# The last batch of a cross attention is normalised one tile later, and VectorE takes weight halves ahead of scales in the last stage

### What is the reference?

```python
x = x + xattn(layernorm(x), ctx)            # softmax(q k^T / sqrt(32)) v, then @ wo + bo
u = layernorm(x)
a = u + performer_causal(layernorm(u)) @ wo # phi(q) . cumsum(phi(k) v^T) / (phi(q) . cumsum(phi(k)))
                                            # phi(t) = relu(t) + 0.001
x = x + a + gelu(layernorm(a) @ w1 + b1) @ w2 + b2
n = layernorm(x)
h = silu(q4(n) @ q4(w_gate).T) * (q4(n) @ q4(w_up).T)
x = x + q4(h) @ q4(w_down).T                # q4: scale = max|block of 16| / 6, then round to the 4-bit grid
```

### What was edited?

In the seam between cross and self attention: VectorE no longer normalises the last batch right after the first tile's low half; it does so in the step of the third tile, after that step's first two masked products. ScalarE first copies the two banks (sums and denominators) to SBUF, ahead of the rest of its self attention work, and TensorE waits for both copies before it turns the first features. GpSimd adds the last batch's bias after the third tile's input sum, and SyncE stores the batch after loading the third tile; the last weights and the last two rows are loaded ahead of that store, and GpSimd waits for those rows only where it first uses them. In the feed-forward stage's step of the second opening: VectorE takes the low half of weight piece 10 before the second hidden product instead of the third, and the second chunk's scales and the first chunk's rounding come after the third chunk's low halves.

```diff
@@ -296 +296 @@
     for k in range(depth):
         step(Tile(B // UNROLL, k))
+
+
+def nth(s, k):
+
+    return isinstance(s.n, int) and (s.n, s.k) == (0, k)
@@ -381 +386 @@
         sp.dma_start(x_t[:, s.ring(2)], x_v[s.n][s.k]).then_inc(x_loaded[s.ring(2)], 16)
-    def sync(sp):
+    def sync(sp, store_last):
         def step(s):
             if s.exists():
                 load_tile(sp, s)
+            if nth(s, 2):
+                store_last()
             if drain(s) == 0:
                 stage.after.load_first(sp)
@@ -411 +418 @@
         pool.tensor_tensor(rstd[:, k:k + 1], st[:, k, 9:10], half[:], ALU.pow).then_inc(rstd_ready[k], 1)
-    def pool_step(pool, s, await_room=None):
+    def pool_step(pool, s, await_room=None, add_last_bias=None):
         if s.exists():
             pool.wait_ge(x_loaded[s.ring(2)], START + s.back(s.ring(2)).count(8, 16))
             await_count(pool, x1_ready, s.count(plus=-1))
             pool.tensor_tensor(xbo[s.ring(2)][:], x_t[:, s.ring(2)], rows["bo"][:], ALU.add).then_inc(xbo_ready, 1)
+            if add_last_bias and nth(s, 2):
+                add_last_bias()
             rsqrt(pool, 0, s)
             pool.wait_ge(u_ready, START + s.count(plus=1))
@@ -431 +440 @@
             rsqrt(pool, 2, e)
             pool.wait_ge(zn_ready, START + e.count(plus=1))
+            if nth(e, 0):
+                pool.wait_ge(rows_loaded, START + 80)
             pool.tensor_tensor(zs[:], zn[:], rows["s2"][:], ALU.mult).then_inc(zs_ready, 1)
             pool.wait_ge(zs_ready, START + e.count(plus=1))
             pool.tensor_tensor(z_out[:, e.ring(2)], zs[:], rows["b2"][:], ALU.add).then_inc(z_ready, 1)
-    def gpsimd(pool):
+    def gpsimd(pool, add_last_bias):
         def step(s):
             if drain(s) is not None:
                 stage.after.weights_lo(pool, drain(s))
-            pool_step(pool, s)
+            pool_step(pool, s, add_last_bias=add_last_bias)
         pipeline(nc, pool, step, 3, first=1)
@@ -455 +466 @@
         act.activation(attT[0][:], att_t[:, s.ring(2)], ACT.Copy).then_inc(attT_hi, 1)
+    def turned_hi(act, e):
+        act.wait_ge(t2, START + e.count(plus=1))
+        act.activation(yT[0][:], bank[1], ACT.Copy).then_inc(yT_hi, 1)
+
     def act_step(act, s):
         e = s.back(1)
-        if e.exists():
-            act.wait_ge(t2, START + e.count(plus=1))
-            act.activation(yT[0][:], bank[1], ACT.Copy).then_inc(yT_hi, 1)
+        if e.exists() and not nth(e, 0):
+            turned_hi(act, e)
         e = s.back(3)
         if e.exists():
@@ -547 +561 @@
         dve.tensor_tensor(yT[1][:], bank[1], yT[0][:].bitcast(F32), ALU.subtract).then_inc(yT_lo, 1)
-    def dve_step(dve, s):
+    def dve_step(dve, s, normalise_last=None):
         e = s.back(1)
-        if e.exists() and not (isinstance(e.n, int) and (e.n, e.k) == (0, 0)):
+        if e.exists() and not nth(e, 0):
             turned_lo(dve, e)
         e = s.back(3)
@@ -568 +582 @@
             mask_products(dve, e, 0)
             mask_products(dve, e, 1)
+        if normalise_last and nth(s, 2):
+            normalise_last()
         e = s.back(3)
         if e.exists():
@@ -603 +619 @@
             dve.tensor_scalar(kT[:], bank[6], eps_k, None, ALU.add).then_inc(kT_ready, 1)
-    def vector(dve):
+    def vector(dve, normalise_last):
         def step(s):
             if s.exists():
                 input_lo(dve, s)
-            dve_step(dve, s)
+            dve_step(dve, s, normalise_last)
         dve_step(dve, Tile(0, 1))
@@ -665 +681 @@
         transposes(pe, bank[6], relu_k[:], t3)
-    def tensor(pe):
+    def tensor(pe, await_banks):
         def step(s):
             e = s.back(1)
@@ -726 +742 @@
         queries(pe, Tile(0, 0))
         keys_values(pe, Tile(0, 0))
+        await_banks()
         turn_features(pe, Tile(0, 0))
         pipeline(nc, pe, step, 3, first=2)
@@ -775 +792 @@
         pairs = sc.at("x_pairs", [P, HG, 2, S], F32, 81)
         total = sc.at("x_total", [P, DC, HG, S], F32, 85)
+        last_sums, last_den = sc.at("x_last_sums", [P, D], F32, 73), sc.at("x_last_den", [P, D], F32, 75)
         more_pairs = sc.at("x_more_pairs", [P, HG, 2, S], F32, 101)
         part = sc.at("x_part", [P, HG, S], F32, 93)
@@ -877 +895 @@
                 sp.dma_start(attT[i], out_t[:]).then_inc(stored, 16)
+            def store_last():
+                store(LAST)
+                sp.wait_ge(stored, START + 16 * B)
+
             def macro(i, ahead=True):
                 load_ctx(i + 1, 1)
@@ -917 +939 @@
             late.load_weights(sp, 2)
             late.load_weights(sp, 3)
-            store(LAST)
+            late.load_weights(sp, 4)
+            sp.wait_ge(scored, START + B * NS)
             late.load_last_rows(sp)
-            late.load_weights(sp, 4)
-            sp.wait_ge(stored, START + 16 * B)
-            late.sync(sp)
+            late.sync(sp, store_last)
             late.after.sync(sp)
             late.after.after.sync(sp)
@@ -981 +1002 @@
             pool.wait_ge(late.rows_loaded, START + 48)
             late.pool_step(pool, FIRST, lambda: pool.wait_ge(scored, START + LAST * NS + (NS - DC + 1)))
-            add_bias(LAST)
-            pool.wait_ge(late.rows_loaded, START + 80)
-            late.gpsimd(pool)
+            late.gpsimd(pool, lambda: add_bias(LAST))
             late.after.gpsimd(pool)
             late.after.after.gpsimd(pool)
@@ -1071 +1090 @@
                     late.input_hi(act, SECOND)
             act.wait_ge(pv_done, START + B * NS)
+            late.turned_hi(act, FIRST)
+            act.wait_ge(den_done, START + B)
+            act.activation(last_sums[:], bank[:, 4], ACT.Copy).then_inc(den_out, 1)
+            act.activation(last_den[:], bank[:, 5], ACT.Copy).then_inc(den_out, 1)
             late.scalar(act)
             late.after.scalar(act)
@@ -1128 +1151 @@
             def normalise_last():
-                dve.wait_ge(den_done, START + B)
+                dve.wait_ge(den_out, START + LAST + 2)
                 dve.wait_ge(out_ready, START + LAST)
-                dve.reciprocal(recip[:], bank[:, 5]).then_inc(recip_ready, 1)
+                dve.reciprocal(recip[:], last_den[:]).then_inc(recip_ready, 1)
                 dve.wait_ge(recip_ready, START + B)
-                dve.tensor_tensor(recip[:], bank[:, 4], recip[:], ALU.mult).then_inc(normed, 1)
+                dve.tensor_tensor(recip[:], last_sums[:], recip[:], ALU.mult).then_inc(normed, 1)
             def macro(i):
@@ -1186 +1209 @@
                     late.normalise_input(dve, FIRST)
             late.turned_lo(dve, FIRST)
-            normalise_last()
-            late.vector(dve)
+            late.vector(dve, normalise_last)
             late.after.vector(dve)
             late.after.after.vector(dve)
@@ -1401 +1423 @@
             sum_up(NS - 2)
             sum_up(NS - 1)
-            late.tensor(pe)
+            late.tensor(pe, lambda: pe.wait_ge(den_out, START + LAST + 2))
             late.after.tensor(pe)
             late.after.after.tensor(pe)
@@ -2085 +2107 @@
     def vector(dve):
+        def hidden_scales(e, g):
+            c, m = CHUNKS[g]
+            dve.wait_ge(h_ready, START + e.count(3, g + 1))
+            await_count(dve, hq_ready, e.count(3, g - 2))
+            block_scales(dve, h[:, c:c + m], h_scales(g), m, h_chain, START + e.count(12, 4 * g))
+
         def round_hidden(e, g):
@@ -2110 +2138 @@
                 if e1.exists():
                     b = (3 * e1.k + g) % 2
-                    if opening(s) == 2 and g == 2:
+                    if opening(s) == 2 and g == 1:
                         down_lo(dve, 10)
                     if opening(s) == 1 and g == 2:
@@ -2127 +2155 @@
                     dve.tensor_tensor(hT[1][:, cols], bank[4 + b][:, 0:m], hT[0][:, cols].bitcast(F32),
                                       ALU.subtract).then_inc(hT_lo, 1)
-                if e1.exists():
-                    dve.wait_ge(h_ready, START + e1.count(3, g + 1))
-                    await_count(dve, hq_ready, e1.count(3, g - 2))
-                    block_scales(dve, h[:, cols], h_scales(g), m, h_chain, START + e1.count(12, 4 * g))
+                if e1.exists() and not (opening(s) == 2 and g == 1):
+                    if opening(s) == 2 and g == 2:
+                        hidden_scales(e1, 1)
+                        round_hidden(e1, 0)
+                    hidden_scales(e1, g)
                 if g == 0 and s.exists():
                     input_grid(dve, s)
-                if g > 0 and e1.exists():
+                if g > 0 and e1.exists() and not (opening(s) == 2 and g == 1):
                     round_hidden(e1, g - 1)
             if s.exists() and opening(s) != 1:
```

(2 more changed lines are left out.)

### Where does the old version spend its time?

One profiled execution on the slowest core, in us unless ns is written; L12 is line 12 of the kernel. 1 busy time (PEld: TensorE's weight loads), 2 busy tenths in 40 slices (PEclk: granted clock), 3 DMA queues, 4 the chain that ended last, 5 costly groups with the idle time before them and its releaser, 6 DMA issues.

```text
span 3542.4 us, 77850 instructions
## 1 busy us (share of the span) xinstructions
PE 3448.8 (97%) x32204; PEld 2690.9 (76%) x32204; DVE 1748.1 (49%) x3286; ACT 1109.2 (31%) x1280; POOL 2034.7 (57%) x1174
## 2 busy tenths in 40 slices
PE   7999999999999999999999999998999899989999
PEld 5777777777777777777777777776777788878887
DVE  5323333233332333333323333356888588789997
ACT  2233333333333333333333333351112322321111
POOL 2177877778777777787777877822444500023332
PEclk9999999999999999999999999999999999999999
DMA  3211110110110101111111011021112322410000
GB/s 122 76 40 34 37 34 28 43 42 29 34 46 25 46 28 43 34 37 34 32 39 46 28 43 34 25 76 52 48 53 79 125 98 98 131 65 25 20 22 18
DMA packets 83371, 174.64 MB, mean 49 GB/s; under 512 B 7184, under 2 KB 43152, under 8 KB 73872
## 3 DMA queue, kind: packets, MB, share of 16 engines
q1 hardware_dynamic: 82512, 168.14, 14.1%
q10 hardware_dynamic: 576, 2.10, 0.2%
HBM read 136.39 MB, written 33.82 MB: 48 GB/s over the span
## 4 chain that ended last, share of the span: by engine, by line
PE 87%; DVE 6%; issue 2%; POOL 1%; DMA 1%; ACT 1%; SPq 0%; ACTq 0%; DVEq 0%; POOLq 0%
PE a_bank L92 62%; PE a_bank L1229 7%; PE a_bank L1256 7%; PE a_bank L1244 6%; PE a_bank L1239 2%; DVE s_rden L557 1%; DVE s_am L517 1%; PE a_bank L2206 1%; DVE s_st L104 1%; POOL m_w L1618 0%; DMA m_w_raw<-in_w 0%; PE a_bank L1275 0%; POOL s_rstd L412 0%; ACT x_probsT L1014 0%; DMA m_ff_src<-in_w_ff 0%
## 5 line engine op out<-in xcount | busy, mean ns | idle before, releaser
L1089 DVE TENSOR_REDUCE x_maxima<-a_bank 128x1 f32<-128x512 f32 x960 | 593.0, 682 | 1226.4 <-PE a_bank L1229 1226.4
L92 PE MATMUL a_bank<-x_wv,x_ctx 128*128 128x512 f32 x3072 | 747.7, 397 | 2.5 <-DVE x_maxima L1083 2.5
L92 PE MATMUL a_bank<-x_ctx,x_wk 128*128 128x512 f32 x3072 | 742.3, 396 | 2.0 <-POOL x_ctx L937 2.0
L840 POOL TENSOR_TENSOR x_pairs<-x_probsT 128x1024 f32<-128x1024 f32 x240 | 572.8, 2387 | 273.1 <-ACT x_probsT L1006 273.1
L92 PEld LDWEIGHTS a_bank<-x_wv,x_ctx 128*128 128x128 f32 x3072 | 565.4, 188 | 169.0 <-DVE x_maxima L1089 27.3
L92 PEld LDWEIGHTS a_bank<-x_ctx,x_wk 128*128 128x128 f32 x3072 | 564.8, 188 | 137.9 <-issue 14.1
L1006 ACT ACTIVATE x_probsT<-a_bank 128x2048 f32<-128x2048 f32 x240 | 451.7, 1882 | 329.1 <-PE a_bank L1244 329.1
L999 ACT ACTIVATE x_v<-a_bank 128x512 f32<-128x512 f32 x256 | 152.9, 597 | 612.1 <-PE a_bank L92 612.1
L995 ACT ACTIVATE x_k<-a_bank,x_bk 128x512 f32<-128x512 f32 x256 | 176.2, 688 | 483.8 <-PE a_bank L92 483.8
L937 POOL TENSOR_TENSOR x_ctx<-x_ctx_raw,x_ctx 128x2048 fp32r<-128x2048 f32 x64 | 296.3, 4629 | 5.0
L1229 PE MATMUL a_bank<-x_k,x_q_max 32*128 32x512 f32 x2048 | 283.5, 633 | 2.5 <-DVE x_maxima L1083 2.5
(11 more groups left out here) (202 smaller groups left out, 3976.0 us busy)
## 6 DMA issues: line engine op xcount, KB each, us to landing
x_ctx_raw<-in_ctx SPq DMA_DIRECT2D x64, 1024.0 KB, 4.9
m_ff_src<-in_w_ff SPq DMA_DIRECT2D x44, 192.0 KB, 2.5
wq_ff<-m_ff_dst SPq DMA_DIRECT2D x44, 192.0 KB, 1.9
m_w_raw<-in_w SPq DMA_DIRECT2D x32, 256.0 KB, 2.8
f_w_in<-wq_ff SPq DMA_DIRECT2D x22, 256.0 KB, 3.5
q_x<-in_x SPq DMA_DIRECT2D x16, 256.0 KB, 4.1
q_all<-q_out SPq DMA_DIRECT2D x16, 256.0 KB, 2.2
x_q_max<-q_all SPq DMA_DIRECT2D x16, 256.0 KB, 5.3
```

Source lines behind the costliest of these rows:

```text
L92: mm = pe.matmul(out, lhs[a], rhs[b], start=first and n == 0, stop=last and n == 2)
L840: eng.tensor_tensor(pairs[:], probs(i, s)[:, :, 0:2], probs(i, s)[:, :, 2:4], ALU.add).then_inc(paired, 1)
L1089: dve.tensor_reduce(maxima[:, c, g * HG + j:g * HG + j + 1], banks[:, j], AX.X, ALU.max).then_inc(maxed, 1)
```

### What were the times without the change?

| | before |
|---|---|
| median of 3 runs | 3542.54 us |
| the profiled execution | 3544.18 us |
| its span | 3542.4 us |
| TensorE matmul busy (PE) | 3448.8 us, 97% of the span |
| VectorE busy (DVE) | 1748.1 us, 49% |
| GpSimd busy (POOL) | 2034.7 us, 57% |
| ScalarE busy (ACT) | 1109.2 us, 31% |
| granted TensorE clock, mean | 0.993 of full speed |

### Did it help?

Run time stayed within half a per cent, down by 0.39%.

The kernel after takes 3528.18 us (median of 6 runs, 3526.11 to 3530.60) against 3542.57 us of the kernel before (median of 6 runs, 3540.34 to 3543.53): 14.4 us less. The ratio is 0.9961, with a 95% interval of 0.9949 to 0.9972. The profiled execution's span is 3525.7 us.

A forecast was written before the change was run, and what follows sets the result against it. TensorE, busy for 97% of the span, was taken to bound the kernel, so only its waits could give time back. 11.2 - 0.5 + 3.7 = 14.4 us less gave 3528 us, with a range of 3523 to 3534.

The forecast's parts named there:

- the first wait: Seam from cross to self attention: TensorE's 11.29 us wait for the first features should go whole; 11.2 us in the sum.
- a loss to the moved normalisation: Third tile of the seam: 4.0 us of work against 2.90 us of idle VectorE; 0.5 us taken as reaching TensorE.
- the second wait: Last stage: TensorE's 7.02 us wait for a low half of the down weights nearly goes; about 3.7 us stay won.
- the forecast delay: Seam: the third tile's addition on VectorE comes some 1.1 us later because of the normalisation.
- the 2.8 us of slack: Last stage: the next input's low half ended at 3185.04, and TensorE took it at 3187.84.
- the 1.1 us of idle VectorE: Last stage: VectorE itself gains only about the 1.11 us that it idled.
- The other side: Seam and last stage: both waits only move later; normalisation (4.0 us) and bias addition (1 us) delay TensorE: 3547 us; slower 0.02.

### Why was the prediction right?

The forecast was 3528 us and the measured time 3528.18 us: 14.4 us less than before, as its sum of 11.2 - 0.5 + 3.7 said (the first wait, a loss to the moved normalisation, the second wait). The main cause: TensorE's wait of 11.3 us for the first features of the self attention is gone. With the seam's part alone the kernel took 3530.73 us against 3543.11 us, and the stretch around that wait was 10.9 us shorter in the trace. In the last stage, TensorE's wait of 7.0 us for low halves of weights was in part won: 3.6 us. That the total came out to 0.2 us is in part luck: the runs of the kernel after alone spread over 4.5 us, and by the trace the three terms are 11.9 - 0.9 + 3.6 us.

- **That the whole first wait goes: right.** The addition for the second tile had stood behind 4.0 us of reciprocal and multiply, and then idled 8.5 us behind a GpSimd sum, which stood behind the last batch's bias sum and 6.0 us of waiting for late row loads. It now starts right after the low half ahead of it; the features are ready 1.2 us before TensorE comes to them, and the wait is gone. Freeing GpSimd alone is not enough: with the normalisation put back to its old place and all else kept, TensorE waited 3.55 us for the features, the stretch was 4.1 us longer and the kernel took 3531.71 us. So about 7 us came with freeing GpSimd's queue of the late row loads and the last bias, and 3 to 4 us with taking 4.0 us of VectorE work off the chain; the move alone, with GpSimd's queue as it was, was not run. No cost of the copies of the two banks is seen: ScalarE had made both 0.6 us after TensorE began its 8.5 us of projections.

- **That 0.5 us of the normalisation would reach TensorE: the size of the loss was near, the reason was not.** The argument was that 4.0 us of work meet 2.9 us of idle VectorE, which delays the third tile's addition by 1.1 us. In the kernel after, VectorE began that addition only 0.2 us after TensorE had delivered the third tile's product (2418.81 against 2413.16 + 5.48 = 2418.64 us), and no later product of the stretch waited for it. What was lost instead is 0.9 us of TensorE's own time: this product took 5.48 us instead of 4.60 us, because the clock granted to TensorE was 0.51 of full, its lower level, after a wait of 2.99 us. Up to the start of that product the gain was 11.9 us ((2425.85 - 2399.58) - (2413.16 - 2398.80)); after it, 11.0 us were left. The slow product also hid the forecast delay: had it taken 4.60 us, it would have ended at 2417.76, and the addition would have come 1.05 us behind it. How much of that would have reached TensorE no run shows.

- **That only 3.7 of the 7 us in the last stage would be won: right, 3.6 us.** The low halves came early enough to cut the wait of 7.0 us to 1.4 and 0.8 us, and 2.2 us came up before the next tile's gate product, as the 2.8 us of slack and the 1.1 us of idle VectorE had it. The slack did go: the input's low half was ready 2.80 us before TensorE took it in the kernel before, and 0.06 us before in the kernel after (3170.26 + 0.68 against 3171.00). That is 2.7 of the 3.6 us; the other 0.9 us is what VectorE itself gained. With this part alone the kernel took 3537.97 us against 3543.11 us, and the stretch was 3.6 us shorter.

- **What the forecast had not seen there:** it put the remaining wait down to the work that stood ahead of the next input's low half. With that low half taken first the kernel took 3527.37 us, the 2.2 us wait was gone, and 2.0 us appeared one tile later; over the two tiles the distance was 42.6 us either way. In the kernel after, VectorE was busy for 9.6 of the 10 us up to the gate product that waited, and for 22.7 of the 24.3 us behind it. Through this stretch it is VectorE's total that sets the pace, and the new order won only what VectorE had idled and the slack its results had, once.

- **The other side:** a normalisation paid for in series with TensorE, with its bias sum, would have cost 5 us and left 3547 us with both waits moved on to later steps. The first wait did not come back, of the second 2.2 us moved on, and of the 5 us nothing was seen.

### What carries over to other kernels?

Where the bounding engine waits once for a long chain, follow the chain through every in-order queue: here the late item was a load that had been issued behind a store, and GpSimd's wait for it stood ahead of a sum that did not need it. Work that is bound to come can be moved to where its engine idles while the bounding engine is inside a product; 4.0 us moved so cost nothing that could be seen here, beside a product that ran slowly. Where an engine is busy for all of a stretch, putting a waited-for piece of its work first moves the wait to the next piece: price the change by that engine's idle time and by the slack of its results, not by the wait.

### What did the runs show of the hardware?

TensorE's clock fell where TensorE had stood still, and it stayed low into the products that followed. The table by windows (us; PE, PEld, DVE, ACT, POOL busy; then the granted clock, DMA share and GB/s) of the kernel before, from the wait of 11.3 us on, and over the 7.0 us wait:

```profile
2408.00:2419.30 11.30, 0.03 (x1) 0.00 (x0) 5.57 (x18) 0.60 (x1) 4.17 (x5) 0.70 0.57 212
2419.30:2426.00 6.70, 4.49 (x29) 3.57 (x30) 3.79 (x4) 3.40 (x4) 3.22 (x3) 0.74 0.00 1
...
3170.80:3177.80 7.00, 0.01 (x1) 0.00 (x1) 6.79 (x13) 0.00 (x0) 2.86 (x3) 0.71 0.00 0
3177.80:3188.00 10.20, 10.17 (x44) 8.73 (x45) 8.68 (x17) 1.58 (x3) 2.97 (x4) 0.86 0.00 0
```

and of the kernel after:

```profile
2407.30:2413.20 5.90, 2.67 (x29) 2.05 (x27) 3.67 (x4) 3.89 (x5) 2.00 (x2) 0.87 0.00 0
2413.20:2418.60 5.40, 5.40 (x13) 4.25 (x14) 5.37 (x5) 0.00 (x0) 0.00 (x0) 0.51 0.02 3
2418.60:2432.00 13.40, 12.96 (x107) 9.81 (x106) 7.92 (x23) 2.58 (x5) 7.26 (x7) 1.00 0.32 99
...
3161.00:3171.00 10.00, 7.78 (x33) 6.12 (x34) 9.59 (x19) 0.00 (x0) 3.76 (x4) 1.00 0.00 0
```

In the kernel after the fall comes at the end of 5.90 us in which TensorE had been busy for 2.67 us and then waited 2.99 us, and the next 12 products ran at 0.51 of the full clock, which is the lower of its two levels (1.2 and 2.4 GHz): 5.48 us, against 3.04 us for the same 12 at full clock one tile later. So these 12 took 2.4 us more than at full clock. In the kernel after the clock stayed at 1.00 in the last stage, where the 7.0 us wait had gone: the 33 products of the down projection took 7.78 us, against 8.13 us before and 9.12 us in the run with the seam's part alone, where the long wait stood. A wait alone doesn't decide it: before the next tile's gate product TensorE waited 2.17 us both in the kernel after and in the run with the normalisation in its old place, with the same order in this stage, yet the product took 3.02 us in the one, at a granted clock of 1.00, and 4.30 us in the other, at 0.67:

```profile
3174.46 4.30 PE L92 MATMUL a_bank<-f_g,f_xT 128*128 128x512 f32 x12 [2.17 <-DVE f_xT L2095]
```

The Trainium skill ("TensorE: Matmul & The Clock Gate", section "What's actually happening") says that the engine's default state is throttled and that activity releases it, with 1.2 and 2.4 GHz as its two levels; the stretch at 0.51 right after the wait of 2.99 us agrees.

GpSimd and VectorE also slowed one another. In the run with the normalisation in its old place, GpSimd's bias sum of the last batch began 0.03 us after the start of a 2.29 us VectorE subtraction of two SBUF tiles and took 3.16 us, where it takes 1.04 us in the kernel after; the VectorE subtraction that began 0.98 us before its end took 1.53 us instead of 0.68 us. The Trainium skill ("SBUF — State Buffer", section "SBUF: two separate sides") describes a port pair that the two share as an exclusive lock, when a VectorE operation has two SBUF inputs and a GpSimd operation reads SBUF; the trace agrees, since the bias sum ended 0.90 us after the subtraction had, about the time that it takes by itself.
